# Local attention: the queries' inverse norms move from a multiply on VectorE into the scale and bias of ScalarE's exponentials

## The diff under test

The tables carry +8 and masked scores are -1e30, so the maximum is a maximum. VectorE multiplies only the keys by their inverse norms, into b_kn; the rotated queries are transposed as they are, from b_ra, and the scores are those of unnormalised queries. ScalarE's exponential takes the query's inverse norm, one per partition and head, as its scale, and b_bias as its bias, which VectorE makes after the maximum: minus maximum times inverse norm, 128x8, with a wait for its own maximum. Inverse norms are kept in a ring of three, and GpSimd waits for exponentials of three tiles before instead of the last normalising. The cosine product, which overwrites b_ra, waits for the transposes of the last queries.

```diff
...
 HEADS, DIM, WIN = 8, 64, 64
 INNER = HEADS * DIM
 HP = HEADS // 2
-QK_SCALE = -8.0
+QK_SCALE = 8.0
 KEYS = 2 * WIN
 VCOL = DIM + 1
-MASKED = 1e30
+MASKED = -1e30
 
 HID = CH * 4 * 2 // 3
 HCH = -(-HID // P)
...
         hT = sb("hT", [P, 2, SEQ + 1])
         b_sq = sb("b_sq", [P, 2 * INNER])
         b_ss = sb("b_ss", [P, 2 * HEADS])
-        b_rn = sb("b_rn", [P, 2 * HEADS])
-        b_qk_rot = sb("b_qk_rot", [P, 2 * INNER])
+        b_rn = sb("b_rn", [P, 3, 2 * HEADS])
+        b_bias = sb("b_bias", [P, HEADS])
+        b_kn = sb("b_kn", [P, INNER])
         b_ra = sb("b_ra", [P, 2 * INNER])
         b_rb = sb("b_rb", [P, 2 * INNER])
         b_qT = sb("b_qT", [P, HP, P])
...
                 def head_norms(i):
                     m = l * STEPS_B + i
                     pool.wait_ge(b_ss_ready, m + 1)
-                    if m:
-                        pool.wait_ge(rot_ready, m)
-                    inverse_norm(b_rn[:], b_ss[:]).then_inc(b_rn_ready, 1)
+                    if m >= 3:
+                        pool.wait_ge(p_exp, 2 * (m - 2))
+                    inverse_norm(b_rn[:, m % 3], b_ss[:]).then_inc(b_rn_ready, 1)
                     pool.drain()
 
                 def b_step(k):
...
 
                     if half == 0:
                         act.wait_ge(mx_ready, l * STEPS_B + i + 1)
+                    rn = b_rn[:, (l * STEPS_B + i) % 3]
                     for h in range(half * HP, (half + 1) * HP):
+                        head = 2 * (h % HP) + h // HP
                         last = nc.scalar.activation(b_p[:, h], wide[2][:, h * KEYS:(h + 1) * KEYS], ACT.Exp,
-                                                    bias=b_mx[:, h:h + 1], scale=-1.0)
+                                                    bias=b_bias[:, h:h + 1], scale=rn[:, head:head + 1])
                     last.then_inc(p_exp, 1)
 
                 def b_weights_turned(i, half):
...
                     m, at = l * STEPS_B + i, l * UPS + i % UPS
                     if a == 0 and m:
                         dve.wait_ge(rot_ready, m)
+                        dve.wait_ge(qT_ps, m)
                     here = slice(a * INNER, (a + 1) * INNER)
                     mult(b_ra[:, here].rearrange(heads, d=DIM), qk_home(l, i, a).rearrange(heads, d=DIM),
                          t_cos[:, at, a].unsqueeze(1).broadcast_to([P, HEADS, DIM])).then_inc(k_rot if a else q_rot, 1)
...
                     dve.wait_ge(b_rn_ready, m + 1)
                     if m:
                         dve.wait_ge(qT_ps, m)
-                    mult(b_qk_rot[:].rearrange(heads, d=DIM), b_ra[:].rearrange(heads, d=DIM),
-                         b_rn[:].unsqueeze(2).broadcast_to([P, 2 * HEADS, DIM])).then_inc(rot_ready, 1)
+                    mult(b_kn[:].rearrange(heads, d=DIM), b_ra[:, INNER:2 * INNER].rearrange(heads, d=DIM),
+                         b_rn[:, m % 3, HEADS:2 * HEADS].unsqueeze(2).broadcast_to([P, HEADS, DIM])).then_inc(rot_ready, 1)
 
                 def b_maximum(i):
                     m = l * STEPS_B + i
...
                     if m:
                         dve.wait_ge(p_exp, 2 * m)
                     V.tensor_reduce(out=b_mx[:], in_=wide[2][:].rearrange("p (h j) -> p h j", j=KEYS),
-                                    axis=AXX, op=ALU.min).then_inc(mx_ready, 1)
+                                    axis=AXX, op=ALU.max).then_inc(mx_found, 1)
+                    dve.wait_ge(mx_found, m + 1)
+                    V.scalar_tensor_tensor(out=b_bias[:].rearrange("p (r k) -> p r k", r=2),
+                                           in0=b_mx[:].rearrange("p (r k) -> p r k", r=2), scalar=-1.0,
+                                           in1=b_rn[:, m % 3, 0:HEADS].rearrange("p (k r) -> p r k", r=2),
+                                           op0=ALU.mult, op1=ALU.mult).then_inc(mx_ready, 1)
 
                 o_v = wide[0][:].rearrange("p (g c) -> p g c", c=512)[:, :, 0:4 * VCOL].rearrange(
                     "p g (h d) -> p g h d", d=VCOL)
...
 
                 def b_turn(i, a, out):
                     for c in range(HP):
-                        at = a * INNER + c * P
-                        last = T.transpose(out[:, c * P:(c + 1) * P], b_qk_rot[:, at:at + P], ident[:])
+                        here = slice(c * P, (c + 1) * P)
+                        last = T.transpose(out[:, here], (b_ra, b_kn)[a][:, here], ident[:])
                     return last
 
                 def b_turned(i):
```

More of the change, by code:

```diff
@@ L267, in build @@
         rot_sum = sem("rot_sum")
+        mx_found = sem("mx_found")
         mx_ready = sem("mx_ready")
```

## The program it belongs to

```
q = l2norm(q) * qs                    # per token and head
k = l2norm(k) * ksc
q, k = rotary_xpos(q, k)              # linear in each token's q and k
sim  = (q * 8) @ k.T                  # queries of a window, keys of it and the one before
sim  = where(mask, -max_float, sim)
attn = softmax(sim, axis=-1)          # maximum subtracted inside
out  = attn @ v
x    = x + out @ wo
```

## Baseline

| | |
|---|---|
| median of 3 runs | 520.72 us |
| profiled execution, its own time | 520.75 us |
| its span | 519.0 us |
| mean granted TensorE clock | 0.996 |
| TensorE matmul busy | 480.6 us (93%) |
| VectorE busy | 442.9 us (85%) |
| ScalarE busy | 334.9 us (65%) |
| GpSimd busy | 256.3 us (49%) |

### Its profile

One profiled execution on the slowest core, in us unless ns is written; L12 is line 12 of the kernel. 1 busy time (PEld: TensorE's weight loads), 2 busy tenths in 40 slices (PEclk: granted clock), 3 DMA queues, 4 the chain that ended last, 5 costly groups with the idle time before them and its releaser, 6 DMA issues.

```text
span 519.0 us, 13813 instructions
## 1 busy us (share of the span) xinstructions
PE 480.6 (93%) x5324; PEld 354.1 (68%) x5324; DVE 442.9 (85%) x935; ACT 334.9 (65%) x775; POOL 256.3 (49%) x232
## 2 busy tenths in 40 slices
PE   7678999999988789999999999979999999999992
PEld 3345666666665466777777789847777777878992
DVE  6757789988789999999999867699999999995775
ACT  3545465555544676878888764557888888886351
POOL 4486978898435335243342333334243342422476
PEclk9999999999999999999999999999999999999998
DMA  5500000000000011121121202001021321210002
GB/s 168 144 1 3 1 2 2 2 1 3 2 1 22 22 28 39 24 49 43 30 47 27 49 19 74 1 21 45 22 47 37 83 46 26 49 43 15 4 11 71
DMA packets 21838, 17.19 MB, mean 33 GB/s; under 512 B 9699, under 2 KB 17293, under 8 KB 21773
## 3 DMA queue, kind: packets, MB, share of 16 engines
q1 hardware_dynamic: 21772, 16.31, 12.8%
HBM read 5.69 MB, written 1.05 MB: 13 GB/s over the span
## 4 chain that ended last, share of the span: by engine, by line
PE 45%; POOLq 20%; DVE 13%; issue 11%; POOL 5%; ACT 3%; DVEq 1%; DMA 1%; SPq 0%; ACTq 0%
POOLq L481 18%; PE wide L1539 7%; PE wide L1685 6%; PE bank L1650 4%; PE wide L1565 4%; PE wide L1629 4%; PE wide L1598 4%; PE bank L1539 3%; DVE b_ra L1150 2%; PE bank L1640 2%; DVE b_qk_rot L876 2%; PE wide L1616 2%; PE bank L1616 2%; PE wide L1695 2%; ACT b_p L755 2%
## 5 line engine op out<-in xcount | busy, mean ns | idle before, releaser
L480 POOL TENSOR_TENSOR b_rn<-b_ss,power 128x16 f32<-128x16 f32 x32 | 93.4, 2919 | 154.4 <-DVE b_ss L1143 154.4
L755 ACT ACTIVATE b_p<-wide,b_mx 128x128 f32<-128x128 f32 x256 | 69.5, 382 | 44.7 <-DVE b_mx L1166 44.7
L480 POOL TENSOR_TENSOR a_rn<-a_ss,power 128x64 f32<-128x64 f32 x7 | 76.7, 10952 | 14.8 <-DVE a_ss L944 14.8
L1539 PE MATMUL wide<-b_wqkv,hT 128*128 128x512 f32 x126 | 66.4, 616 | 3.8 <-DVE b_ra L876 2.9
L1403 PEld LDWEIGHTS wide<-a_f 64*128 64x128 f32 x768 | 45.4, 187 | 12.9 <-issue 11.5
L1403 PE MATMUL wide<-a_f 64*128 64x128 f32 x768 | 51.5, 280 | 2.3 <-DVE a_S L876 1.9
L624 ACT ACTIVATE a_S<-wide 128x512 f32<-128x512 f32 x32 | 19.1, 597 | 42.9 <-PE wide L1403 42.9
L1565 PEld LDWEIGHTS wide<-ident,b_qk_rot 128*128 128x128 f32 x256 | 29.0, 141 | 25.6 <-DVE b_qk_rot L876 15.8
L1685 PE MATMUL wide<-c_hT,c_w 128*128 128x256 f32 x192 | 46.4, 380 | 0.0
L876 DVE TENSOR_TENSOR a_S<-wide,causal 128x1024 f32<-128x1024 f32 x32 | 38.9, 1217 | 6.8 <-PE wide L1403 6.8
L1166 DVE TENSOR_REDUCE b_mx<-wide 128x8 f32<-128x1024 f32 x32 | 39.0, 1218 | 5.4 <-PE wide L1598 4.2
(11 more groups left out here) (167 smaller groups left out, 1109.1 us busy)
## 6 DMA issues: line engine op xcount, KB each, us to landing
b_vb<-b_v SPq DMA_DIRECT2D x64, 130.0 KB, 2.4
b_wqkv<-L_ffn_wqkv SPq DMA_DIRECT2D x2, 768.0 KB, 5.2
result<-xn SPq DMA_DIRECT2D x8, 128.0 KB, 1.8
xs<-xs SPq DMA_DIRECT2D x32, 31.8 KB
c_w<-L_ffn_w SPq DMA_DIRECT2D x4, 170.5 KB
x<-L_attn_x SPq DMA_DIRECT2D x1, 512.0 KB, 6.1
b_wo<-L_ffn_wo SPq DMA_DIRECT2D x2, 256.0 KB, 6.3
x<-L_attn_x SPq DMA_DIRECT2D x2, 128.0 KB, 2.3
```

The source lines that it names most:

```text
L480: G.tensor_tensor(out, x, power[:, 0:1].broadcast_to(list(out.shape)), ALU.pow)
L755: last = nc.scalar.activation(b_p[:, h], wide[2][:, h * KEYS:(h + 1) * KEYS], ACT.Exp, bias=b_mx[:, h:h + 1], scale=-1.0)
L1539: return T.matmul(out, hT[:, i // UPS % 2, at:at + P], b_wqkv[:, a * INNER:(a + 1) * INNER], start=True, stop=True)
```

## Expected

TensorE was taken to pace the settled attention at 8.25 us a tile, VectorE's round close behind at 8.02. Sum: 520.7 + 1.5 + 1.1 - 1.0 + 0.5 = 522.8 us, range 520.3 to 526.5.

## Measured

Change in run time: +5.6%.

The changed kernel takes 549.82 us (549.12 to 550.57, 4 runs) against 520.72 us (520.08 to 521.02, 4 runs): ratio 1.056, 95% interval 1.0548 to 1.0573, 29.1 us slower. The forecast was 522.8 us, with a range of 520.3 to 526.5.

A forecast was written before the change was run, and what follows sets the result against it.

The forecast's parts named there:

- The failed step: In ScalarE's 256 exponentials, a scale read per partition may lengthen each; 5 ns each would be 1.3 us, allowed 0.5 us.
- The path: Second path of the attention round: maximum, eight exponentials, squares, sum of squares, sines and cosines, next maximum; the product adds 0.25 us.
- Half the multiply: VectorE's normalising multiply of 1.22 us halved, 0.6 us a tile; regained only at layers' ends, about 1 us in all.
- The product behind the maximum: Small VectorE product between maximum and exponentials, 0.25 us with two hand-overs: +1.5 us in overlapped tiles, +1.1 us in settled ones.
- 2.6 us gross: The product's cost before gains: +1.5 us on some six overlapped tiles and +1.1 us on 22 settled tiles.
- the 1.5 forecast: Where attention overlaps the rest of the first part, some six tiles lose 0.25 us each, +1.5 us.
- The way to the faster side: Overlapped tiles: product's delay hidden, VectorE's shorter queue counts, six times 0.35 us plus 1 us at ends: 517.6 us; faster 0.15.

## Looking back

### Why the prediction was wrong

**The main cause: the scale operand.** The change gives each of the 256 exponentials its scale as a column of a tile instead of as a number in the instruction. One 128x128 exponential went from 382 to 469 ns for it, eight in a row from 2.17 to 2.90 us. The old kernel with only this operand changed (a constant column of -1, the same arithmetic) took 543.16 us against 520.79, +22.4 us. The changed kernel with a constant as the scale (it leaves out the queries' norms) took 523.79 us instead of 549.82.

**The failed step** was the size of one term. The forecast allowed 0.5 us in all for a scale read per partition, with 5 ns on each exponential (1.3 us) as the most that it considered. Measured, it is 87 ns each and 0.73 us for the eight of a tile, on a path that had 0.23 us to spare. The term had no row behind it, though the trace of before had rows that hint at its size. Instructions of ScalarE by shape, the kernel before:

```profile
L624 ACT ACTIVATE xnT_all<-wide 128x256 f32<-128x256 f32 x3 | 1.1, 383 | 3.0 <-PE wide L1353 2.9
L794 ACT ACTIVATE c_gelu<-wide,c_b 128x256 f32<-128x256 f32 x48 | 19.2, 471 | 26.7 <-PE wide L1685 26.7
L800 ACT ACTIVATE c_hT<-wide,c_lb,c_lg 128x256 f32<-128x256 f32 x4 | 2.3, 572 | 0.0
```

All are 128x256 from PSUM. The first, a copy, reads nothing per partition; the second reads a bias (88 ns more); the third a bias and a scale (c_lb and c_lg among its inputs, another 101 ns). Their functions differ too, so the rows alone don't prove the price; the run with only the operand changed does. As an estimate from them, 8 times 101 ns is 0.81 us a tile, and the round of 8.02 us with 0.25 us for the product would have become 8.02 + 0.25 + 0.81 = 9.08 us, against TensorE's 8.25. The Trainium skill, "ScalarE: Activation LUTs", section "What ACT_TABLE_LOAD costs", gives the same rule: each per-partition operand adds about 93 ns to an ACTIVATE. This case agrees, with 87 ns between the kernel before and the changed one.

**The path was right.** The forecast had VectorE and ScalarE in one round: maximum, exponentials, squares, sum of squares, sines and cosines, next maximum, 8.02 us long, 0.23 us below TensorE's 8.25, with the normalising multiply beside it. The settled rounds follow from that sum: 8.22 us with the product and no scale operand, 8.76 with the scale operand alone, 8.96 with both. The rounds that overlap the linear attention and the last of each layer have other lengths. So a lengthening on this path is free for its first 0.23 us in the rounds that TensorE paces, and costs in full beyond. That is why the parts don't add up: the scale operand costs 22.4 us on its own and 26.0 us once the product has used the slack.

**Half the multiply is worth almost nothing: right, a little overestimated.** The forecast gave it a gain at the layers' ends alone, 1 us after the product's cost there. The multiply fell from 1.22 to 0.69 us on 32 tiles. Alone, without scale operand and product, this brought 0.9 us (519.87 us against 520.79); VectorE spends the rest waiting for the squares. With scale operand and product both in place, the kernel with the full multiply took 550.25 us, the one with half of it 549.82.

**The product behind the maximum: right in size, low in total.** Forecast were 0.25 us a tile; it takes 0.17 us and delays the exponentials by 0.20 us. Added to the kernel with only the multiply halved, it cost 3.9 us, 519.87 to 523.79, where the forecast had 2.6 us gross. The first six rounds of layer 0 lost 1.6 us (53.42 to 54.98), close to the 1.5 forecast. The other rounds of 8.02 us became 8.22 too, four of them at the start of layer 1 (8.02 us without it), and the forecast had counted these as paced by TensorE; layer 1 lost 0.9 us in all.

**The way to the faster side** (the product hidden, VectorE's shorter queue counted in the tiles that overlap the linear attention) didn't happen. From the first to the sixth maximum there the kernel before takes 44.86 us. With only the multiply halved it is 44.88 us, so the shorter queue brings nothing. With the product added it is 46.24 us, so the product isn't hidden. The changed kernel takes 49.91 us.

### What to carry to other kernels

Moving a per-partition factor from one large multiply into the operands of many small activations pays a price per instruction, here 87 ns on each of 256. Before costing a new operand form, look in the trace for instructions of one shape and memory with and without it. Then find out on which round the lengthened instructions lie: here VectorE was 85% busy and 17 us of its work could go for 0.9 us, while 0.7 us a tile on ScalarE, 65% busy, cost 22.

### What else the runs showed of the hardware

**A clock that falls in one layer and not in the other.** In the last round of each layer of the changed kernel TensorE waits 2.19 us for the exponentials before the last transposes. After this wait its granted clock stayed at 1.00 (2.4 GHz) in layer 0; in layer 1 it fell to 0.50 (1.2 GHz) for about 3 us. First the transposes and mask matmuls of the two layers, then two stretches (from and to, length, TensorE's busy time and count, granted clock, DMA share, GB/s):

```profile
305.03 0.63 PE L1575 MATMUL wide<-ident,b_kn 128*128 128x128 f32 x4 [2.19 <-ACT b_p L759]
...
307.34 0.41 PE L1594 MATMUL wide<-masks,ident_bf 64*64 64x512 bf16 x4
...
490.31 0.63 PE L1575 MATMUL wide<-ident,b_kn 128*128 128x128 f32 x4 [2.19 <-ACT b_p L759]
...
493.87 0.64 PE L1594 MATMUL wide<-masks,ident_bf 64*64 64x512 bf16 x4
```

```profile
306.00:308.70 2.70, 2.70 (x53) 1.00 0.47 107
491.30:494.30 3.00, 3.00 (x19) 0.50 0.43 95
```

The last round took 8.17 us in layer 0 and 9.78 us in layer 1, so the fall costs 1.6 us of the 28.2. It is a consequence of the longer exponentials as far as these runs go. The old kernel with the scale operand alone waits 1.99 us there and has one fall (9.59 and 7.96 us), with operand and product and the full multiply it has two (9.82 and 9.78 us); the three kernels with a constant scale wait 0.6 to 1.3 us and have none. So the 22.4 us of the scale operand alone and the 26.0 us on top of the product hold about one such fall each, by the profiled executions. What decides whether the clock falls after such a wait isn't shown.

**A clock that moved nothing.** The granted TensorE clock of the first 27 us differed between the profiled executions: 1.00 before, 0.81 in the changed kernel, 0.87 with the scale operand alone, 0.81 with the product and a constant scale, 1.00 with neither, 0.94 with both and the full multiply. The first maximum started at 169.81 us before and at 169.45 after.
